# Softmax denominators repeated in spare value columns and turned on VectorE, in a gated cross-attention and expert kernel

**Trace summary.** How to read it: one execution, slowest core, us unless ns; L and a number is a source line. 1 busy time by engine, 2 the same in 40 slices (tenths; PEclk the granted TensorE clock), 3 DMA queues, 4 the chain that set the end, 5 groups by cost and what they waited for, 6 DMA issues and landing times.

```text
span 451.8 us, 6881 instructions
## 1 busy us (share of the span) xinstructions
PE 345.0 (76%) x1966; PEld 183.0 (41%) x1966; DVE 269.9 (60%) x739; ACT 173.5 (38%) x380; POOL 156.7 (35%) x178
## 2 busy tenths in 40 slices
PE   2968739997989869979897987598957573976861
PEld 2754213331344335525334324145745352744540
DVE  3586976997897955858998984422735641211110
ACT  2363216455667536663654652274302000111100
POOL 8722022302031100111201104432566737676671
PEclk9998987996999989998999996699968955868665
DMA  5845870281291636578185274636445602323220
GB/s 144 282 142 137 186 141 1 62 211 39 79 195 42 136 70 163 135 195 204 47 165 121 74 157 118 175 86 174 119 128 172 187 35 65 115 74 121 85 86 16
DMA packets 48415, 55.17 MB, mean 122 GB/s; under 512 B 10740, under 2 KB 38134, under 8 KB 48380
## 3 DMA queue, kind: packets, MB, share of 16 engines
q1 hardware_dynamic: 42492, 42.11, 37.9%
q0 software_dynamic: 5888, 12.62, 9.7%
HBM read 28.46 MB, written 14.70 MB: 96 GB/s over the span
## 4 chain that ended last, share of the span: by engine, by line
DMA 33%; PE 21%; SPq 16%; issue 12%; DVE 10%; POOL 4%; ACT 3%; POOLq 0%; DVEq 0%; ACTq 0%
SPq L483 8%; DMA out<-xs,ids 7%; PE bank L786 7%; DMA xs<-token_rows,ids 6%; DMA den_pack<-pv 5%; DMA rec_row<-rec_rows 3%; DMA rec_rows<-rec_pack 3%; DMA qstack<-qp 3%; SPq L475 2%; SPq L507 2%; DMA xs<-in_L_ffn_expert_w 2%; PE bank L710 2%; PE bank L686 2%; PE bank L669 2%; POOL xs L1273 2%
## 5 line engine op out<-in xcount | busy, mean ns | idle before, releaser
L831 ACT ACTIVATE probs<-bank 128x512 f32<-128x512 f32 x160 | 86.4, 603 | 52.5 <-PE bank L669 34.7
L1010 DVE TENSOR_REDUCE mx<-bank 128x3 f32<-128x462 f32 (+1 forms) x192 | 97.6, 574 | 7.8 <-PE bank L646 7.7
L786 PE MATMUL bank<-ewT,xsT 128*128 x184 | 61.8, 474 | 12.9 <-ACT xsT L938 12.6
L1178 DVE SCALAR_TENSOR_TENSOR xs<-bank,xs 128x256 f32<-128x256 f32 x46 | 20.1, 478 | 75.8 <-PE bank L788 75.8
L1273 POOL DMA_INDIRECT xs<-token_rows,ids x46 | 47.3, 1029 | 49.3 <-DVE ids L1169 21.1
L1282 POOL DMA_INDIRECT out<-xs,ids x46 | 47.3, 1029 | 38.8 <-DVE xs L1178 27.6
L646 PE MATMUL bank<-kblock,qp 128*128 128x462 bf16 (+1 forms) x192 | 53.4, 354 | 7.2 <-DVE mx L1010 6.1
L669 PE MATMUL bank<-qstack,kstack 97*128 97x512 bf16 x128 | 44.2, 409 | 16.4 <-DMA qstack<-nmT 7.1
L938 ACT COPY xsT<-bank 128x512 f32<-128x512 f32 (+1 forms) x24 | 13.6, 573 | 101.7 <-PE bank L773 99.6
L786 PEld LDWEIGHTS bank<-ewT,xsT 128*128 128x128 f32 x184 | 39.4, 237 | 27.2 <-issue 20.8
L1254 POOL TENSOR_TENSOR qp<-rq,qp 128x512 bf16<-128x512 f32 x16 | 18.4, 1157 | 68.8 <-ACT qp L898 68.8
(11 more groups left out here) (150 smaller groups left out, 441.1 us busy)
## 6 DMA issues: line engine op xcount, KB each, us to landing
qstack<-qp SPq DMA_DIRECT2D x48, 256.0 KB, 5.2
token_rows<-shared_b SPq DMA_DIRECT2D x8, 1026.0 KB, 7.5
xn<-in_x SPq DMA_DIRECT2D x8, 512.0 KB, 5.8
shared_b<-in_x SPq DMA_DIRECT2D x8, 512.0 KB, 5.5
rec_row<-rec_rows SPq DMA_DIRECT2D x16, 256.0 KB
xs<-in_L_ffn_expert_w SPq DMA_DIRECT2D x2, 1024.0 KB, 7.0
pv<-pv SPq DMA_DIRECT2D x64, 32.0 KB, 2.0
kstack<-kp SPq DMA_DIRECT2D x24, 80.0 KB, 2.8
```

What stands on the lines that cost most here:

```text
L786: pe.matmul(F[:, q * D:(q + 1) * D], xsT[:, j % 2, q, kc * P:(kc + 1) * P], ewT[:, bass.ds(e, 1), kc, :], start=kc == 0, stop=False)
L831: act.activation(probs[:, g % 2, k, :], F[:, :], ACT.Exp, scale=SCALE).then_inc(probs_done, 1)
L1010: dve.tensor_reduce(mx[:, t, :].rearrange("p (h c) -> p h c", c=C)[:, lo:hi, c], F[:, 0:(hi - lo) * KV].rearrange("p (h k) -> p h k", k=KV ...
```

**Starting point.**

| | before |
|---|---|
| time, median of 3 runs | 447.51 us (447.26 to 452.32) |
| the profiled execution's own time | 453.49 us |
| its span | 451.8 us |
| PE busy (matmul) | 345.0 us, 76% |
| PEld busy (weight load) | 183.0 us, 41% |
| DVE busy | 269.9 us, 60% |
| ACT busy | 173.5 us, 38% |
| POOL busy | 156.7 us, 35% |
| mean granted TensorE clock | 0.873 |

**Reference program.**

```python
q = (layernorm(x) @ w_q.T).reshape(B, 1024, 16, 16)
k = (ctx @ w_k.T).reshape(B, 154, 16, 16)
v = (ctx @ w_v.T).reshape(B, 154, 16, 16)
attn = softmax(einsum('bqhd,bkhd->bhqk', q, k) * 0.25, axis=-1)
x = x + tanh(g_xattn) * (einsum('bhqk,bkhd->bqhd', attn, v).reshape(B, 1024, 256) @ w_o.T)
z = layernorm(x)
probs = softmax(z @ router_w.T + router_b); e = argmax(probs)
x = x + tanh(g_ffn) * max(probs) * (z @ expert_w[e].T + expert_b[e])
```

**Modification.**

- The ones column of the values becomes 16 ones columns, so that the sum of a head stands on all 16 spare partitions.
- VectorE transposes each output straight from PSUM (`turn`, 32 a run), takes two reciprocals of 128x16, and transposes them back with a broadcast (`recip`). The transfers `den_load`, `merge`, `rec_store` and `rec_load` are gone.
- ScalarE's copy of the output multiplies by a 0/1 column, and GpSimd adds the two (`pair_values`, 16 a run).
- The rough score works on four heads at a time, in 64 partitions, where it worked on eight in 128: `kblock` is half as large, consecutive pieces take alternate halves of the partitions, and every third pair of pieces takes one head of each of two token tiles. Each of the six loads of a `qstack` and a `kstack` becomes two of half the partitions.
- All step tables and the assignment of PSUM banks are made anew. SyncE's list gets shorter and its loads of x stand earlier in it.

```diff
-    HEADS3 = [(0, 3), (3, 6), (6, 8)]
+    HB = HPC // 2
-        kblock = sb("kblock", [P, C, HPC, KV], BF16)
+        kblock = sb("kblock", [P, C, HB, KV], BF16)
-        pv = sb("pv", [P, 2, 2, HALF])
-        den_pack = sb("den_pack", [P, 2, 32])
-        rec_pack = sb("rec_pack", [P, 32])
-        rec_row = sb("rec_row", [P, HALF])
+        pv = sb("pv", [P, 2, HALF])
+        pv_more = sb("pv_more", [P, HALF])
+        sums_at = sb("sums_at", [P, 2, HALF])
+        rec = sb("rec", [P, HALF])
+        rec_one = sb("rec_one", [P, 16, 2])
+        side = sb("side", [P, 2])
...
-                    "weigh": pv_out, "weigh_rest": pv_out, "project": x1_done, ...
+                    "weigh": sums_done, "weigh_rest": sums_done, "project": x1_done, ...
+        def rough_piece(n):
+            b, hf, c, i, a = n // 48, n % 48 // 24, n % 12 // 6, n % 6 // 2, n % 2
+            t = TH * hf + 2 * (n % 24 // 12)
+            jobs = [(0, t + i, 0, 3)] if i < 2 else [(0, t, 3, 4), (1, t + 1, 3, 4)]
+            return b, hf, c, slice(64 * a, 64 * a + 64), jobs
...
                     for i, (q, _) in enumerate(PARTS):
-                        sp.dma_start(qstack[i:MROW:NP, :, part(hf)],
-                                     qp[q][:, :, part(hf if q == 0 else 0)]).then_inc(qstack_in, 16)
+                        for a in range(2):
+                            sp.dma_start(qstack[i:MROW:NP, a * HPC:(a + 1) * HPC, part(hf)],
+                                         qp[q][a * 64:(a + 1) * 64, :, part(hf if q == 0 else 0)]).then_inc(qstack_in, 16)
...
-                g = sp_at.get(("den_load", step))
-                ...
-                u = sp_at.get(("merge", step))
-                ...
-                u = sp_at.get(("rec_store", step))
-                ...
-                u = sp_at.get(("rec_load", step))
...
-                    pe.matmul(F[:, 0:(hi - lo) * KV], qp[0][:, c, t * P:(t + 1) * P], kblock[:, c, lo:hi, :],
-                              start=True, stop=True).then_inc(made["rough"], 1)
+                    for at, t, lo, hi in jobs:
+                        mm = pe.matmul(F[:, at * KV:(at + hi - lo) * KV], qp[0][rows, c, t * P:(t + 1) * P],
+                                       kblock[rows, c, lo:hi, :], start=True, stop=True)
+                    mm.then_inc(made["rough"], 1)
...
-                    act.copy(pv[:, u % 2, par, :], F[:, :]).then_inc(pv_out, 1)
+                    if par == 1 and u >= 1:
+                        act.wait_ge(values_done, u)
+                    to = pv_more[:, :] if par else pv[:, u % 2, :]
+                    act.mul(to, F[:, :], side[:, par:par + 1]).then_inc(pv_out, 1)
...
+                g = dve_at.get(("turn", step))
+                if g is not None:
+                    u, par = g // 2, g % 2
+                    if u >= 1:
+                        dve.wait_ge(turned, 2 * u)
+                    dve.wait_ge(made["weigh_rest"], u + 1)
+                    dve.wait_ge(pv_out, g + 1)
+                    dve.transpose(sums_at[:, par, :], bank[bank_of["weigh", g]][:, :]).then_inc(sums_done, 1)
                 u = dve_at.get(("recip", step))
                 if u is not None:
-                    dve.wait_ge(den_in[2 * (u % 2)], 16 * (u // 2 + 1))
-                    dve.wait_ge(den_in[2 * (u % 2) + 1], 16 * (u // 2 + 1))
                     if u >= 1:
-                        dve.wait_ge(rec_stored, 32 * u)
-                    dve.reciprocal(rec_pack[:, :], den_pack[:, u % 2, :]).then_inc(rec_done, 1)
+                        dve.wait_ge(attn_done, u)
+                    dve.wait_ge(sums_done, 2 * u + 2)
+                    for par in range(2):
+                        of = sums_at[:, par, :].rearrange("p (k s r) -> p k s r", s=2, r=16)[:, :, 1 - par, 0]
+                        dve.reciprocal(rec_one[:, :, par], of).then_inc(turned, 1)
+                    dve.wait_ge(turned, 2 * u + 2)
+                    dve.transpose(rec[:, :].rearrange("p (k s r) -> p k s r", s=2, r=16),
+                                  rec_one[:, :, :].unsqueeze(3).broadcast_to([P, 16, 2, 16])).then_inc(rec_done, 1)
                 u = dve_at.get(("norm", step))
...
-                    dve.wait_ge(merged[u % 2], 64 * (u // 2 + 1))
-                    dve.wait_ge(rec_in, 16 * (u + 1))
+                    dve.wait_ge(rec_done, u + 1)
+                    dve.wait_ge(values_done, u + 1)
...
-                    dve.tensor_tensor(attnT[:, pr, part(hf)], pv[:, u % 2, 0, :], rec_row[:, :], ALU.mult
+                    dve.tensor_tensor(attnT[:, pr, part(hf)], pv[:, u % 2, :], rec[:, :], ALU.mult
...
-                        col = 16 * (1 - par)
-                        link(pool.memset(vals[:, :, :, par, :, col:col + 1], 1.0))
+                        cols = slice(16 * (1 - par), 16 * (1 - par) + 16)
+                        link(pool.memset(vals[:, :, :, par, :, cols], 1.0))
...
+                u = pool_at.get(("pair_values", step))
+                if u is not None:
+                    pool.wait_ge(pv_out, 2 * u + 2)
+                    pool.tensor_tensor(pv[:, u % 2, :], pv[:, u % 2, :], pv_more[:, :], ALU.add
+                                       ).then_inc(values_done, 1)
```

More of the change, by code:

```diff
@@ L12 @@
 AX_X = mybir.AxisListType.X
+AX_XY = mybir.AxisListType.XY
 EPS = 1e-5
 PE_STEPS = {
[L19 to L28, removed]
[8 rows of a table removed]
@@ L50 @@
[L50 to L55, removed]
+    "rw_turn": (0,),
+    "w_turn": (1, 3, 4),
+    "ctx_turn": (2, 11, 28, 163),
+    "keys": (5, 24, 108, 233),
@@ new lines @@
+    "x_turn": (6, 7, 9, 10, 26, 27, 95, 96, 104, 105, 139, 140, 182, 183, 241, 242),
+    "values": (8, 18, 160, 297),
+    "query": (12, 13, 19, 33, 55, 102, 113, 117, 173, 180, 232, 239, 304, 307, 368, 374),
+    "rough": (14, 15, 16, 17, 20, 21, 22, 23, 29, 30, 31, 32, 34, 35, 36, 37, 42, 43, 44, 45, 46, 47, 48, 49, 50, 51,
[8 rows of a table added]
+    "wo_turn": (25,),
+    "ew_turn": (38, 39, 40, 41, 121, 130, 151, 166),
+    "max_turn": (52, 107, 174, 234, 298, 360, 422, 479),
+    "score": (62, 63, 64, 67, 68, 71, 72, 75, 76, 78, 79, 80, 85, 86, 87, 88, 90, 97, 98, 99, 114, 115, 116, 118,
[7 rows of a table added]
@@ new lines @@
+    "weigh": (77, 89, 94, 103, 123, 141, 147, 154, 199, 205, 221, 222, 267, 269, 276, 288, 329, 333, 347, 355, 381,
+        394, 395, 407, 446, 457, 470, 471, 496, 500, 513, 515),
+    "weigh_rest": (91, 106, 144, 157, 207, 223, 271, 291, 335, 357, 396, 409, 459, 473, 502, 517),
+    "project": (134, 138, 211, 215, 254, 259, 310, 311, 385, 389, 461, 463, 488, 492, 523, 524),
+    "x2_turn": (167, 170, 240, 246, 284, 285, 341, 342, 408, 410, 477, 478, 510, 512, 529, 530),
+    "logits": (179, 251, 294, 350, 416, 481, 514, 532),
@@ L56 @@
+    "lg_turn": (181, 255, 299, 356, 417, 484, 516, 534),
+    "rank": (363, 536),
+    "inv": (401, 413, 541, 542),
+    "s_turn": (427, 472, 480, 482, 518, 519, 520, 526, 528, 533, 537, 539, 543, 545, 547, 548, 551, 553, 555, 556,
         559, 561, 563, 565),
-    "expert": (480, 503, 513, 514, 516, 519, 525, 527, 532, 535, 539, 540, 544, 547, 549, 550, 552, 554, 556, 558,
+    "expert": (436, 476, 483, 506, 521, 522, 525, 527, 531, 535, 538, 540, 544, 546, 549, 550, 552, 554, 557, 558,
         560, 562, 564, 566),
@@ L60 @@
 ACT_STEPS = {
[L61 to L73, removed]
[6 rows of a table removed]
[L80 to L85, removed]
+    "tanh": (0,),
+    "rw_copy": (1,),
+    "bias_part": (2, 6, 15),
+    "w_copy": (3, 5),
+    "ctx_copy": (4, 12, 24, 98),
+    "k1": (7, 21, 64, 135),
+    "xt_copy": (8, 9, 11, 13, 22, 23, 51, 55, 58, 59, 84, 85, 106, 107, 139, 140),
+    "v_copy": (10, 18, 97, 173),
+    "q1": (14, 17, 19, 25, 30, 57, 65, 69, 101, 105, 134, 137, 175, 176, 209, 213),
+    "q2": (16, 20, 28, 40, 56, 60, 79, 83, 104, 122, 150, 151, 178, 179, 225, 226),
+    "ew_copy": (26, 27, 73, 94),
+    "max_copy": (29, 62, 102, 136, 174, 207, 240, 270),
+    "exp": (31, 32, 33, 34, 35, 36, 37, 38, 39, 41, 42, 43, 44, 45, 48, 49, 50, 52, 53, 54, 66, 67, 68, 70, 71, 72,
[6 rows of a table added]
+    "pv_copy": (46, 47, 61, 63, 86, 87, 95, 96, 123, 124, 132, 133, 160, 161, 170, 171, 193, 194, 205, 206, 227, 228,
+        236, 238, 257, 258, 266, 267, 288, 289, 300, 303),
+    "x2_copy": (99, 100, 138, 143, 168, 169, 197, 198, 235, 237, 268, 269, 295, 297, 308, 309),
+    "lgT_copy": (103, 147, 172, 204, 239, 272, 299, 310),
+    "route_exp": (110, 155, 177, 208, 243, 277, 301, 312),
+    "s_copy": (241, 265, 271, 273, 302, 304, 305, 306, 307, 311, 313, 314, 315, 316, 317, 318, 319, 320, 321, 322,
         323, 324, 325, 326),
@@ L89 @@
     "headmask": (0,),
[L90 to L99, removed]
[8 rows of a table removed]
-    "recip": (74, 98, 116, 142, 151, 169, 183, 193, 221, 233, 258, 275, 297, 305, 309, 316),
@@ L118 @@
-    "combine": (304, 310, 315, 318, 319, 320, 327, 329, 330, 333, 336, 337, 340, 341, 342, 343, 344, 345, 346, 347,
-        348, 349, 350, 351),
```

(143 more changed lines are left out.)

63 lines of the change are left out of this document (16 added, 47 removed), and 58 rows, old and new, of tables (ACT_STEPS, DVE_STEPS, PE_STEPS).

**Estimate beforehand.** SyncE's queue was taken to end last often in attention, with VectorE the next limit after about 20 us of slack. From 447.5 us, minus 20 for the transfers, plus 4 for the start, gave about 432 us, range 418 to 448.

**After the run.** New time over old: 0.9516, so faster.

| | before | after |
|---|---|---|
| time, median | 449.81 us (4 runs) | 429.94 us (4 runs, 424.21 to 436.59) |
| ratio to before, 95% interval | | 0.9516 (0.9388 to 0.9644): faster |
| span of the profiled execution | 451.8 us | 434.7 us |
| VectorE busy | 269.9 us | 303.0 us |
| TensorE busy | 345.0 us | 336.9 us |

The profiled execution after, 436.59 us, is the slowest of its four and counts as a slow run, which the ratio leaves out; as the one before, 453.49 us, lies above its median too, the two traces are compared in their parts, and the sizes are taken from the medians.

A forecast was written before the change was run, and what follows sets the result against it.

The forecast's parts named there:

- What ends last in the middle is often the queue of SyncE: Attention, chain 140 to 320 us: denominators' transfers hold 53 us of 180, qstack issues behind them 20 us.
- There is slack for about 20 us before VectorE is the limit: VectorE, 100 to 250 us: 121 busy us become 135 of 150, slack about 15 us, some 5 more outside.
- Against that stand about 4 us in the start: Start: the first qstack gets 12 issues, a loss of about 4 us.
- The rough matmuls may overlap by halves, no gain: TensorE's rough matmuls (53.4 us): overlap by halves counts as slack for TensorE and no gain.
- The end gains nothing: From 400 us: gathers and scatters at a low clock, no gain.
- The other side, 466 us: VectorE in attention: half its 29 us on the path, transfers hidden, plus 4 us start; 0.11 for slower.
- VectorE's 29 us of new work: VectorE: turns and turns back 33 us, reciprocals about level, smaller kblock gives some 4 us back; 29 us net.

**Why the prediction was right, and which of its steps missed.**

The forecast was 432 us with 0.65 for faster by over 2%; measured were 429.94 us, 0.9516 (0.9388 to 0.9644) of the time before.

**The main cause.** The changed kernel is faster because the transfers of the denominators are gone: the old kernel without them, with its order as it was and nothing put in their place (the division and the values of par 1 left out), took 429.65 us, as little as the changed one. In the old kernel's trace VectorE, which works through its list in order, stood still for 20.7 us until these transfers had landed, 16.0 before the multiply and 4.7 before the reciprocal. Without them it had no such wait, and the last exponential ended 23 us earlier. With all 144 issues and their waits kept on a spare tile, and a multiply that waits for none of them, the old kernel took 442.08 us, 12.4 more than without; but VectorE's reciprocals still waited 20.6 us for the sums there. So how much of the 20 us is the place in SyncE's queue and how much the latency of the transfers stays open.

**"What ends last in the middle is often the queue of SyncE": held for the transfers, missed for the loads behind them.** It was read from the chain of waits from 140 to 320 us, with 53 us in the transfers and 20 in issues of `qstack`, which were taken to stand behind the transfers. The transfers were on the path, and taking them out gave about 20 us. But in the old kernel's trace the loads of `qstack` began at most 2.3 us after their data was ready, 3.8 us over all eight, and each was issued at least 15.7 us before the scores that use it. A chain's share names where to look, not what it is worth: once the transfers were out, TensorE was busy 141 of 150 us in the old order, and the next limit stood close behind.

**"There is slack for about 20 us before VectorE is the limit": the size nearly held, its reason did not.** The transfers gave 20 us and VectorE's new work took back about 3. VectorE did reach 138 busy us of 150, where 135 were forecast. But the changed kernel with its turns and reciprocals left out, 38 us of VectorE's work, took 427.06 us, 3 less and within the noise, and the old order without transfers, in which VectorE had no turns at all, also stopped at 429.65. So VectorE's new load isn't what limited the gain. What did isn't shown; that TensorE and VectorE limit it together is a reading of their busy times. Attention also lasted longer than the forecast had it: the last exponential of the old kernel ended at 315.2 us, not at 250.

**"Against that stand about 4 us in the start": missed, in its sign.** The twelve issues of the first `qstack` did take 8.0 us, where six had taken 4.3. The forecast overlooked what the new tables do ahead of them: x is loaded before the weights, the first norm's scaling starts at 13 us in place of 26, and the first exact score ends at 55.7 us in place of 68.6. With only the start put back, and that in part (first exact score at 61.4 us), the changed kernel took 437.96 us, 8 more. The diff showed the loads of x at places 2 and 3 of SyncE's list, where they had been at 8 and 9. In the old kernel the same start was worth less, about 3.5 us by the ratio (0.9921, 0.9872 to 0.9969) and 5.9 by the medians. The term should have been a gain of 4 to 8 us.

**That the sum came so close is in part luck.** 449.8 - 20 (transfers) + 3 (turns) - 8 (start) is 425, and 429.9 was measured. The start alone puts the forecast 12 us too high. Against it stand the 3 us of the turns, about 5 us that aren't assigned, and 2 us by which the old kernel's median rose with its fourth run (449.81 in place of 447.51). The prices come from two different orders and need not add up. Going back to whole rough scores and whole loads gave 427.72 us, so the 5 us may hold 2 of them; the rest may be the new order itself, GpSimd's additions, or the granted clock of TensorE, which was 0.91 from 100 to 250 us in the changed kernel and 0.98 in the old one without transfers. The changed kernel led by 21 us after the first half and by 7 after the last, and its last store of token rows began 19 us earlier (336.9 against 355.5 us), as its order takes the projection and the routing earlier. These were not tried apart.

**"The rough matmuls may overlap by halves, no gain": held.** They were busy 38.4 us in place of 53.4, and the changed kernel with whole rough scores and whole loads took 427.72 us, no more than with both split. The Trainium skill, TensorEngine Tiling (Array Packing), PSUM Bottleneck, says that tiling speeds up TensorE but not the way out of PSUM. The trace agrees: VectorE's maxima over the rough scores took 97.6 us before and 99.2 after, 574 and 576 ns each.

**"The end gains nothing": held.** In the last 52 us GpSimd's gathers and scatters were busy 30.0 us before and 29.6 after; from the last multiply to the end of the span it was 118.4 us before and 115.9 after.

**The other side, 466 us, did not come.** It needed the transfers to be hidden and half of VectorE's 29 us of new work to lie on the path. Taking the transfers out of the old order gave 20 us, and taking the turns and reciprocals out of the changed kernel gave 3, within the noise.

**What to carry to other kernels.**

Transfers on a path cost what the engines stand still for them: ask of each engine's list which step waits for a landing, and what stands behind that step. To price a queue apart from a latency, keep the issues on a spare tile and take every wait of a computing engine away, the reciprocals here included; then look in the trace whether the sum of waits fell or only moved. Before saying that a queue holds up a load, compare the load's first issue with the time when its data was ready. A chain's share says where to look: here 53 us of it were worth 20, so take out the suspected steps alone to see how near the next limit is. When a change remakes the order of every engine, read the first steps of each list as a change of its own, because a better start is carried to the end only as far as no later wait swallows it.

**What the runs showed of the hardware that was not expected.**

**Many issues in a row take longer than a transfer.** Twelve issues for one `qstack` kept SyncE 8.0 us, while one of its loads of 128 KB landed 2.4 us after its issue; with six issues it was 4.3 us and 5.2 us. The Trainium skill, DMA: Bandwidth & Descriptors, Issuing engines are not separate DMA queues, calls the sequencer's time to start a DMA usually small beside the transfer. One issue (0.61 us, median) is here a quarter of a load's 2.4 us, and the twelve together are over three times as long; the measurement decides. The same page's Rules for kernel authors advise one transfer in place of two for two halves of the partitions; the run with whole loads and whole rough scores, 427.72 against 429.94 us, shows neither harm nor gain by the time.

**VectorE's scaling slowed while GpSimd worked.** The first norm's scaling of the second four token tiles in the changed kernel, four operations of 128x256, beside GpSimd's memsets (timelines of that kernel; first VectorE, all four and then the third and the fourth alone, then GpSimd):

```profile
16.40 4.56 DVE L964 TENSOR_SCALAR xn<-xn,mv,rstd 128x256 f32<-128x256 f32 x4
...
17.05 2.02 DVE L964 TENSOR_SCALAR xn<-xn,mv,rstd 128x256 f32<-128x256 f32 x1
...
18.99 1.97 DVE L964 TENSOR_SCALAR xn<-xn,mv,rstd 128x256 f32<-128x256 f32 x1
```

```profile
17.11 1.81 POOL L1233 MEMSET xs<- 128x2064 f32 x1
18.98 1.83 POOL L1234 MEMSET eb<- 97x2048 bf16 x1
```

The first two of the four took 0.41 us each; the other two ended 0.15 us after the memset beside them. The same four take 1.38 us together in the old kernel, where GpSimd had made its constants before them. The 3.2 us lie in the start; whether they cost time there wasn't tried. The Trainium skill, SBUF — State Buffer, SBUF: two separate sides, says that GpSimd and a VectorE operation in a two-port mode take a shared pair of ports in turn, each for its whole instruction. The rows fit that, with two operations held for the length of a memset; whether these operations run in such a mode no run here shows.

**Row groups.** A rough piece kept TensorE busy 278 ns on 128 rows (53.4 us / 192) and 200 ns in alternate halves of 64 rows (38.4 us / 192), although the mean of one matmul changed little (354 and 322 ns) and a third of the pieces are now two matmuls. In the trace, matmuls on different halves can start together, as two of 462 columns at 78.144 and 78.148 us, 366 ns each; on 128 rows two in a row, at 96.170 and 96.374 us, started 204 ns apart.
